# Two-layer graph attention: the first layer's output norm, VectorE's part a step later and eight groups over sixteen chunks

**Trace summary.** One profiled execution on the slowest core, in us unless ns is written; L12 is line 12 of the kernel. 1 busy time (PEld: TensorE's weight loads), 2 busy tenths in 40 slices (PEclk: granted clock), 3 DMA queues, 4 the chain that ended last, 5 costly groups with the idle time before them and its releaser, 6 DMA issues. The chain is left out here.

```text
span 4489.1 us, 73678 instructions
## 1 busy us (share of the span) xinstructions
PE 4254.3 (95%) x29744; PEld 1521.7 (34%) x29744; DVE 3398.5 (76%) x3659; ACT 2565.8 (57%) x4338; POOL 1930.8 (43%) x1109
## 2 busy tenths in 40 slices
PE   6999999999989989989989988499999999999999
PEld 3334234234324324323323322233333333333332
DVE  7776776776776776766766766498898989888898
ACT  6886876876777777777777677423223232322220
POOL 2776676676676676677677678000000000000000
PEclk9999999999999999999999999799999999999999
DMA  7102112012012022022021020212120211212011
GB/s 267 29 20 55 37 42 55 24 55 55 22 57 55 8 71 55 1 78 55 1 78 29 27 78 1 102 53 78 28 76 20 79 52 51 76 29 76 20 58 29
DMA packets 261363, 233.42 MB, mean 52 GB/s; under 512 B 141856, under 2 KB 230304, under 8 KB 254880
## 3 DMA queue, kind: packets, MB, share of 16 engines
q1 hardware_dynamic: 261024, 228.70, 17.5%
HBM read 140.31 MB, written 38.01 MB: 40 GB/s over the span
## 5 line engine op out<-in xcount | busy, mean ns | idle before, releaser
L325 POOL TENSOR_TENSOR a_both<-a_e 128x1024 f32<-128x1024 f32 x512 | 1215.2, 2373 | 860.1 <-PE a_den L779 697.1
L1284 DVE SCALAR_TENSOR_TENSOR b_p<-b_r,b_q,b_mask 128x2048 f32<-128x2048 f32 x512 | 1184.8, 2346 | 150.4 <-PE b_den L1476 141.1
L403 ACT ACTIVATE a_e<-a_e 128x1024 f32<-128x1024 f32 x1024 | 1059.3, 1054 | 373.3 <-DVE a_e L560 359.0
L560 DVE SCALAR_TENSOR_TENSOR a_e<-a_sc,a_limit 128x1024 f32<-128x1024 f32 x1024 | 1201.9, 1216 | 29.0 <-PE a_sc L756 25.0
L1472 PE MATMUL b_num<-b_p,b_u 128*32 128x512 f32 x8192 | 979.3, 596 | 17.0 <-DVE b_p L1284 17.0
L769 PE MATMUL a_num<-a_e,a_v 128*32 128x512 f32 x8192 | 986.3, 599 | 1.0 <-DVE a_part L573 1.0
L755 PE MATMUL a_sc<-a_q_st,a_kh_st 128*128 128x512 f16 x2048 | 784.9, 383 | 107.8 <-DVE a_e L560 100.1
L756 PE MATMUL a_sc<-a_q_st,a_kl_st 128*128 128x512 f16 x2048 | 783.5, 383 | 0.0
L573 DVE TENSOR_TENSOR a_part<-a_num,a_part 128x512 f32<-128x512 f32 x448 | 309.4, 691 | 445.4 <-ACT a_part L427 445.4
L427 ACT ACTIVATE a_part<-a_den 64x512 f32<-64x512 f32 x1024 | 605.2, 591 | 25.0 <-POOL a_ctxT L333 4.9
L1100 POOL PARTITION_ALL_REDUCE b_top<-b_dmax x8 | 3.0, 373 | 1409.9 <-DVE b_dmax L1273 1343.8
(11 more groups left out here) (135 smaller groups left out, 3053.9 us busy)
## 6 DMA issues: line engine op xcount, KB each, us to landing
b_r<-s_rows SPq DMA_DIRECT2D x32, 1024.0 KB, 6.5
a_kh_st<-a_k_hi SPq DMA_DIRECT2D x128, 128.0 KB, 2.3
a_kl_st<-a_k_lo SPq DMA_DIRECT2D x128, 128.0 KB, 2.3
a_h<-x SPq DMA_DIRECT2D x8, 2048.0 KB, 8.7
a_o<-x SPq DMA_DIRECT2D x8, 2048.0 KB, 8.4
b_hv<-x SPq DMA_DIRECT2D x32, 512.0 KB, 5.8
b_xr<-x SPq DMA_DIRECT2D x32, 512.0 KB, 4.1
out<-b_xr SPq DMA_DIRECT2D x32, 512.0 KB, 3.8
```

The source lines that it names most:

```text
L325: nc.gpsimd.tensor_tensor(both[:, ch % 2, :, :], e[:, s, :, :], e[:, s + 1, :, :], ALU.add).then_inc(both_ready, 1)
L403: nc.scalar.activation(tile, tile, ACT.Exp, scale=float(D) ** -0.5).then_inc(p_ready, 1)
L560: nc.vector.scalar_tensor_tensor(e[:, slot(at), :, :], sc[:, 2 * (jt % 2):2 * (jt % 2) + 2, :], -EDGE, spread(limit[:, jt % NT, ib * IW:(i ...
L1284: nc.vector.scalar_tensor_tensor(p[:, jt % PB, :], r[:, n, :], q[:, n, jt:jt + 1], mask[:, jt, :], ALU.max, ALU.mult).then_inc(p_ready, 1)
```

**Starting point.**

| what | value |
|---|---|
| profiled execution | 4490.87 us, span 4489.1 us |
| TensorE busy | 4254.3 us (95%) |
| VectorE busy | 3398.5 us (76%) |
| ScalarE busy | 2565.8 us (57%) |
| GpSimd busy | 1930.8 us (43%) |
| ScalarE exponential, L403, one of two a chunk | 1.054 us |
| ScalarE logarithm of the sums, L415, one for two chunks | 0.582 us |
| ScalarE inverse, L427, two a chunk | 0.591 us |
| GpSimd sum of two tiles, L325, one a chunk | 2.373 us |
| GpSimd part added to ctxT, L333, in seven chunks of eight | 1.282 us |
| GpSimd beta added to the ring, L350, one a group | 1.26 us |
| granted TensorE clock over the span | 0.987 |

**Reference program.**

```python
h = jnp.maximum(_layernorm(x, axis=-1), 0.0)
# _L0_gnn_ref(h, adj, ...):  B=8, N=2048, H=4, Dh=64, chunks of 256 keys
q, k, v = h @ Wq.T + bq, h @ Wk.T + bk, h @ Wv.T + bv        # split into 4 heads
scores = clip(einsum('bhnd,bhjcd->bhnjc', q, kc) / sqrt(Dh), -10, 10)
scores = where(mask == 0, -10.0, scores)
attn = softmax(scores, axis=-1)                    # over each chunk of 256 keys
ctx = einsum('bhnjc,bhjcd->bhnd', attn, vc)        # summed over the chunks
out = ctx @ Wo.T + bo
out = out + h
mu, var = mean(out), mean(square(out - mu))
out = (out - mu) * rsqrt(var + EPS) * gamma + beta
x = x + out
# --- layer 1: a second attention on relu(layernorm(x)), over the same adj ---
```

**Modification.** ScalarE's part of group k moves from chunk 24 + k to chunk 24 + 2k of the batch. VectorE's part of a group, which stood in the same step as ScalarE's, behind the normalisation, moves to the next step and stands between the clips and the normalisation. GpSimd adds beta in chunks 25, 27 and so on to 39. SyncE asks for the ring's loads in another place among the transfers that stack q and k.

```diff
+    POST = 3 * NCH
...
                 stack_q(slice(0, 3 * IW), q_begun)
-                load_pairs(3, 4)
                 sp.wait_ge(scores_ready, t0 + 3 * NT + NT // 2)
                 stack_k(slice(0, N // 2), k_begun)
-                load_pairs(4, 6)
+                load_pairs(3, 4)
                 sp.wait_ge(scores_ready, t0 + 4 * NT)
                 stack_k(slice(N // 2, N), k_stacked)
-                load_pairs(6, 7)
                 stack_q(slice(3 * IW, N), q_stacked)
-                load_pairs(7, 8)
+                load_pairs(4, G_WO)
...
-                if b and 25 <= ch % C_B < 25 + G_WO:
-                    add_beta(b, ch % C_B - 25)
+                k = (ch % C_B - POST - 1) // 2
+                if b and (ch % C_B - POST) % 2 and 0 <= k < G_WO:
+                    add_beta(b, k)
...
-                if pr == 0 and c // NCH == 3 and not first:
-                    k = c % NCH
+                k = (ch % C_B - POST) // 2
+                if (ch % C_B - POST) % 2 == 0 and 0 <= k < G_WO and not first:
...
-                if pr == 0 and ib == 3 and not first:
-                    post(b - 1, k, pj[:]).then_inc(pair_done, 1)
-                    if k == NCH - 1:
-                        dve.wait_ge(pair_done, G_WO * b)
-                        dve.sem_inc(out_ready, 1)
...
+            def post_behind(ch):
+
+                b = ch // C_B
+                k, odd = divmod(ch % C_B - POST, 2)
+                if b and not odd and 0 <= k < G_WO:
+                    post(b - 1, k, pj[:]).then_inc(pair_done, 1)
+                    if k == G_WO - 1:
+                        dve.wait_ge(pair_done, G_WO * b)
+                        dve.sem_inc(out_ready, 1)
+
...
                 if 3 <= ch < CHUNKS + 3:
+                    post_behind(ch - 3)
                     normalise(ch - 3)
```

**Effect.** Change in run time: -2.7%.

The changed kernel takes 4370.49 us (median of 4 runs, 4370.31 to 4371.41) against 4490.55 us before: 120.06 us less, a ratio of 0.9733, 95% interval 0.972 to 0.9746.

What follows compares the result with a forecast made beforehand. A pair of chunks was taken as bound by the fuller of ScalarE (8.26 us) and GpSimd (8.57 us), at 8.7 us. 84.2 - 71.6 = 12.6 us saved a batch, 88 us over seven, gave 4400 us, range 4370 to 4430.

Steps and rivals of the forecast that it cites:

- the wait for the halves: In a chunk with a group, VectorE's 1.47 us of idling until ScalarE has done both halves goes.
- the filling: VectorE's gamma and residual work, about 1.4 us, falls into time that was idle anyway, 1.28 us.
- The place in the step: Gamma and residual land in the odd step ahead of the normalisation, where VectorE idled 1.28 us for ScalarE's inverse.
- The price of a pair: Two chunks with one group take 8.7 us, a little over GpSimd's 8.57 us; sixteen chunks take 69.6 us.
- The residual rows: Group 4's rows, asked for after twelve stacking transfers, may reach GpSimd late: some 2 us added a batch.
- The stretch before: Before the change, eight group chunks and eight bare ones take 84.2 us in each of seven batches.
- The other side: All sixteen chunks run at 12.83 us a pair, 18.4 us more a batch, about 4618 us; chance of slower 0.03.

**Why the prediction was right in its direction and short in its size.**

The forecast was 4400 us, 88 us saved; 120 us were, and 4370.49 us lies inside the range of 4370 to 4430 by half a microsecond. That it still lies inside is luck, since all the terms that missed did so to the same side.

In this part a step is what VectorE does from one chunk's clips to the next one's: it clips a chunk and normalises the third one before it. In an odd step ScalarE also takes the logarithm for two chunks, ahead of its inverse, and in an even step it does the inverse between the chunk's two exponentials. In the changed kernel ScalarE writes a group's two halves behind the even step's exponentials, and VectorE takes them in the odd step that follows.

**The cause.** The main cause of the gain is that VectorE stands still less. Before, it needed a group's two halves in the same step in which ScalarE wrote them, behind the second exponential, and idled 1.27 or 1.47 us for nearly every group, with TensorE waiting in turn for its clips. Moving its part does two things: the halves are ready when VectorE comes to them, and the work stands ahead of the normalisation, in time in which VectorE would wait for ScalarE's inverse. With that move alone and the groups left in eight chunks, the kernel took 4381.02 us, 109.7 of the 120.1 us. With the groups spread over sixteen chunks and VectorE still in ScalarE's step it took 4450.54 us, only 40.1 us less than before. With the groups spread and VectorE in the next step, but behind the normalisation, it took 4423.17 us. So, with the groups spread, the later step is worth 27.4 us and the place ahead of the normalisation another 52.7 us. In the sixteen chunks of the third batch VectorE was idle for 27.3 us before (85.75 - 58.49), and for 11.7 us with the move alone, 22.0 us with the spreading alone, 19.1 us in the later step behind the normalisation and 11.3 us in the changed kernel. The prediction named the wait for the halves as what goes and the filling as what makes VectorE's work cheap, and both held. It did not name TensorE's clock: spells at the low level, granted clock 0.50, lengthened the stretches before by some 6 us in all, and the changed kernel has none in its stretches.

**The place in the step.** The prediction said that gamma and residual, about 1.4 us, would fill 1.28 us in which VectorE was idle before the odd step's normalisation. That step of the argument was wrong. The 1.28 us belong to the even step, and they are still there in the changed kernel (1.29 us). The odd step, into which the work went, had 0.79 us of waiting for the inverse and 0.16 us for the scores, as these rows of the kernel before show:

```profile
939.25 0.69 DVE L573 TENSOR_TENSOR a_part<-a_num,a_part 128x512 f32<-128x512 f32 x1 [0.79 <-ACT a_part L427]
940.11 2.36 DVE L560 SCALAR_TENSOR_TENSOR a_e<-a_sc,a_limit 128x1024 f32<-128x1024 f32 x2 [0.16 <-PE a_sc L756]
```

The work filled these and made the step 4.27 us long instead of 3.99. That filling is real: with the same work in the same step but behind the normalisation, there was a wait of 0.91 us again, and the step took 5.27 us.

**The price of a pair.** A pair of chunks with one group was put at 8.7 us, a little over a sum of GpSimd's mean durations, 8.57 us. A pair took 8.50 us, and the sixteen chunks 68.4 us where 69.6 us were forecast: the term was 1.2 us a batch too long. GpSimd's instructions overlap by 0.02 to 0.06 us each, so that two sums, two parts and one beta take 8.41 us back to back, as a kernel with every group one chunk later shows. The 128x512 additions take 1.28 us on GpSimd and 0.69 us on VectorE, 1.86 times as long. The Trainium skill, GPSIMD Engine Reference, section "Performance versus the Vector engine", puts a two-input f32 add on GpSimd at 1.96 times VectorE's time for 2048 elements. The trace agrees roughly, at 512 elements.

**The residual rows.** 2 us a batch were set aside for the rows of group 4 coming late. There was no such wait: in all 56 additions of beta GpSimd was never idle for the rows, and the loads landed in 3.2 us (median). This term was nothing.

**The stretch before.** Sixteen chunks, eight with a group and eight without, were put at 84.2 us. They took 85.2 us, the mean of seven batches. The sum left out that the first step with a group took 7.50 us instead of 7.00 in six of the seven, that the last one took 6.16 us instead of 5.83, and that the first bare steps fell under the low clock in five. The three terms make 1.2 + 2 + 1.0 = 4.2 us a batch, 30 us over seven, and 2 us of the gain lie outside the stretches: the miss of 32 us.

**The other side.** The prediction's warning was that one group in a pair might upset the engines as much as two did, at 12.83 us a pair. That did not happen. Even with the groups spread and VectorE still waiting in ScalarE's step, a pair took 9.87 us, because the bare step after a long one shrank from 3.99 to 2.87 us.

**What bounds the stretch now.** TensorE is busy for 66.59 of the 68.40 us, GpSimd has 8.41 us of work in a pair of 8.50 us, and VectorE's odd step has no gap. With every group one chunk later, so that VectorE's part fell into the step with the larger gap, a pair took 8.41 us, which is GpSimd's work back to back. The kernel still took 4370.29 us, since TensorE then waited 1.23 us for the shared bank at the first transpose and the 1.8 us a batch were lost again. Which engine holds a pair at 8.50 us in the changed kernel was not shown.

**What to carry to other kernels.**

When two in-order engines hand a piece of work on within one step, put the taker's half a step later, so that the giver's half falls under work that the taker has anyway; and put it ahead of an instruction that waits, not behind it (4370 against 4423 us here, for one line moved). Spreading such pieces out paid less here: 40.1 us alone, and 10.5 us on top of the move. When several engines are nearly full, filling a gap on one of them may bring little: here it took 0.09 us off a pair before GpSimd was full. Before a bare step's length is used in a sum, look at what precedes it: after a long step it is shorter.

**What the runs showed that was not expected.**

- A step without a group took 3.99 us after bare steps, in the kernel before, and 2.87 us after a step with a wait, in the kernel with the groups only spread: the other engines catch up during the wait.
- ScalarE with two groups in a pair ran 9.04 us without waiting, though a sum of means (4 x 1.054 + 0.582 + 4 x 0.591 + 4 x 0.551) gives 9.37 us: the two instructions that write a group's halves took 1.04 us, not 1.10, and the next exponential began 0.06 us before they were over.
- TensorE's busy time for the same sixteen chunks of the third batch fell from 70.72 to 66.59 us. Over the seven batches before it was 69.1 us with one spell at the low clock, 70.7 with two and 72.05 with three, some 1.5 us for each. So about 3 of the 4.1 us were only the lower clock; where the rest comes from stays open.
